# Scores one unit at a time, and three pieces of VectorE's and ScalarE's order moved forward, in a cross-attention and feed-forward kernel

## The chip, the cores and the metric

The kernel runs on one core of a Trainium2 chip. A core has TensorE (PE, matrix products), VectorE (DVE), ScalarE (ACT), GpSimd (POOL) and SyncE (SP, which issues the transfers). Each engine runs its own instruction list in order, and semaphores tie the lists together. The metric is the time of one execution on the device in microseconds (us); lower is better.

## The reference

One transformer block on x of 8 batches x 128 rows x 512 columns. Its core:

```
n = layernorm(x)
q = (n @ Wq + bq)                      # 32 heads of 128
k, v = split(ctx @ Wkv + bkv)          # 8 key/value heads, each for 4 query heads
attn = softmax(q . k / sqrt(128))      # per batch, 128 x 128 per head
x = x + (attn @ v) @ Wo + bo
n = layernorm(x)
y = n @ W_base.T + b_base              # 512 x 512
alpha = softmax(log(prior + eps) + n @ router_W.T + router_b)   # over 4 experts
x = x + y + sum_e alpha_e * (2 * (n @ A_e.T) @ B_e.T)           # adapters of rank 8
```

## The kernel before

All large products are made from values split into a high and a low part (names ending in _hi and _lo), each product as three matmuls: high by high, low by high, high by low. ScalarE makes the high parts by rounding copies (L709), VectorE or GpSimd the low parts as differences (L982 on VectorE, L564 on GpSimd).

The attention is cut into 64 units. Unit u = 8g + b is the four query heads of key/value head g in batch b. A slot of the program belongs to each unit, with some slots before and after: every engine runs `for u in ALL_SLOTS`, u from -8 to 65, and the order of its calls inside one slot is written out by hand. LAST is 56, the first slot of the last head group. In slots 56 to 63 the sums of all heads of one batch after another are finished, so the second layer norm and the feed-forward of batch b follow there, in slots 57 to 65: `turn` is the batch whose normalised rows are transposed in a slot, `mix` the one whose adapter is finished in it, one slot later.

What a unit goes through, with the lines:

- TensorE: scores (L1276, single fp32 matmuls 128x128, four heads, two per head, into score_ps); three slots ahead of its attention's own slot.
- VectorE: neg_max, the row maxima (L1046). ScalarE: exps (L806), four instructions that also give the sums. VectorE: normalise (reciprocal L1057, product L1059) and turn_blocks (L1067, turned), a transposition in 32x32 blocks.
- SyncE: the turned rows go to memory and come back in another order as pt_raw (L450, L455).
- ScalarE: pt_hi (L709). VectorE: pt_lo (pt_low, L982); for the last units GpSimd makes pt_lo.
- TensorE: attend, the product with v (L1212 to L1214 into att_ps). attend(t) waits for pt_lo of unit t and for ot_lo of unit t - 1, and stands in slot t - 1.
- ScalarE: ot_hi (store_ot, L819). VectorE: ot_lo (ot_low, L1072).
- TensorE: project, 12 matmuls with Wo (L1302 into out_ps). VectorE: add_y (L1081) adds them to the rows y.

Per slot TensorE also makes a few of the products for the next head group's queries (qx_ps and qy_ps; 14 sets of six matmuls per group, spread over its eight slots). Results are picked up by store_qx on ScalarE (L797) and store_qy on VectorE (L1095, into q_first, q_one and q_two).

For a finished batch: row statistics (L994, L999, L1002) on VectorE, the reciprocal root by a power on GpSimd (L588), second_norm on VectorE (L1006, into the tile q_one, which is free by then), transposes on TensorE (L1242 into qx_ps), turn_x2 on ScalarE (two copies, q_first and xn_hi), xn_lo on GpSimd, lora_in (L1356), gates (L1122 to L1138), the turning of za and its split into za_stack (store_zat on ScalarE, za_low on VectorE), base products and lora_out, then the last sum (L1196).

Which units are scored in a slot is the list scored_in (L313), which TensorE's loop reads (L1393). A score matmul of unit v waits until the exponentials of unit v - 2 have been made, since score_ps has two halves.

Of the kernel before, what the change touches and what calls it, by code (L numbers as in the profile page):

```python
# [22 lines left out]
B = 8  # L23
# [4 lines left out]
UNITS = G * B  # L28
# [71 lines left out]
def build(nc, x, ctx_t, wq, wk, wv, wo, bq, bk, bv, bo, w_base, b_base, lora_a, lora_b,  # L100
          router_w, router_b, prior, active, out):
    stack = ExitStack()
    with stack:
# [206 lines left out]
        def unit(u):  # L310
            return 0 <= u < UNITS

        def scored_in(u):  # L313

            return [v for v in (u + 3, u + 4) if unit(v)] if u % 2 else []

# [49 lines left out]
        LAST = UNITS - B  # L366
# [340 lines left out]
        def _(act):  # L707
# [180 lines left out]
            for u in ALL_SLOTS:  # L888
# [5 lines left out]
                if w == 0 or u == -1:  # L894
                    for o_group, h in parts[:2]:
                        high_o(o_group, h)
                if unit(u + 3):
                    exps(u + 3)
# [8 lines left out]
                if turn is not None and u >= UNITS:  # L907
                    turn_x2(turn)
                if mix is not None:
                    store_zat(mix)  # L910
# [14 lines left out]
                if u == LAST + 1:  # L925
                    act.wait_ge(az_done, 2)
                    copy(az[:, :, :], qx_ps[:, 1, 0:C * (JR + E_ACT)].rearrange("p (c n) -> p c n", c=C)).then_inc(az_stored, 1)
                if turn is not None and u < UNITS:
                    turn_x2(turn)
# [15 lines left out]
        def _(dve):  # L945
# [209 lines left out]
            def b_low():  # L1155
                rows = slice(JR, 2 * JR)
                dve.wait_ge(bsel_hi, 3)
                minus(b_stack[rows, :], qy_ps[rows, 1, :], b_stack[rows, :].bitcast(F32)).then_inc(bsel_stored, 1)

            for u in ALL_SLOTS:  # L1160
                turn, mix = ffn_batches(u)
                late = u % B == 0
                if unit(u + 1) and pt_early(u + 1):
# [6 lines left out]
                if u == -1:  # L1170
                    pt_low(1)
                if unit(u + 3):
                    normalise(u + 3)
                    turn_blocks(u + 3)
                if unit(u) and projects_first(u):
                    add_y(u)
                if mix is not None:
                    za_low(mix)
                if unit(u + 1):
                    ot_low(u + 1)  # L1180
# [4 lines left out]
                if unit(u) and not projects_first(u):  # L1185
                    add_y(u)
                if LAST <= u < UNITS:
                    dve.wait_ge(y_added, u + 1)
                    row_stats(u - LAST, u - LAST)
                if turn is not None:  # L1190
                    gate_logits(turn)
                if LAST <= u < UNITS:
                    row_aggr(u - LAST, 1, B + u - LAST)
# [4 lines left out]
                if turn is not None and turn < B - 2:  # L1198
                    gate_inputs(turn)
                if LAST <= u < UNITS:  # L1200
                    second_norm(u - LAST)
# [269 lines left out]
```

## Time and profile before

| | us |
|---|---|
| median of 3 runs | 581.08 (580.97 to 582.29) |
| the profiled execution | 580.63 |
| its span, first to last instruction | 578.5 |

Busy in the span: TensorE 567.7 us, VectorE 373.0, ScalarE 328.4, GpSimd 285.2. In the page's 40 slices TensorE is at 9 tenths or more in all but the first, the 36th (506 to 521 us) and the last, and its granted clock is at full speed throughout. A row of a timeline reads: start, duration, engine, line, operation, output <- inputs, shape, count, and in brackets the idle time of the engine just before with what ended it. Records of matmuls overlap each other, because a matmul's own time is longer than the step from one to the next.

### The profile page before, as it was taken

To read this page: it belongs to the slowest core of one execution; us is meant where nothing else is said; L and a number is where in the kernel's file an instruction comes from. 1 tells how busy PE (TensorE), PEld (TensorE's weight loads), DVE (VectorE), ACT (ScalarE), POOL (GpSimd) and SP (SyncE) were. 2 spreads that over 40 slices of the span, in tenths; PEclk is the share of its full clock that TensorE was granted. 3 is DMA by queue.
4 is the path that set the end of the run, shared out by engine and by line. 5 is a ranking of instruction groups with operands and counts; after the bars stand their busy time and mean duration, and the time that the engine had idled before them with its cause. 6 is when DMAs were issued, how large, how long until landed. Compare 5 with 4: busy or idle time off the path is not lost.

```text
span 578.5 us, 8936 instructions
## 1 busy us (share of the span) xinstructions
PE 567.7 (98%) x2782; PEld 472.9 (82%) x2782; DVE 373.0 (64%) x655; ACT 328.4 (57%) x981; POOL 285.2 (49%) x296
## 2 busy tenths in 40 slices
PE   8999999999999999999999999999999999989997
PEld 7888888878887888888888888888888888868885
DVE  3973221366786777667776876686677667877654
ACT  6245476466647655566656466656655566644421
POOL 2467697554766474446424552645274313533331
PEclk9999999999999999999999999999999999999999
DMA  8977745446544553454445445544643546232301
GB/s 288 349 222 208 261 133 213 107 149 183 151 112 127 179 143 92 144 148 147 127 130 167 117 115 150 157 113 118 188 141 83 147 112 200 74 74 56 110 36 56
DMA packets 78258, 84.28 MB, mean 146 GB/s; under 512 B 8434, under 2 KB 51442, under 8 KB 77956
## 3 DMA queue, kind: packets, MB, share of 16 engines
q1 hardware_dynamic: 78212, 83.72, 49.1%
q8 instruction: 23, 0.38, 0.3%
q14 instruction: 23, 0.19, 0.1%
HBM read 54.33 MB, written 29.36 MB: 145 GB/s over the span
## 4 chain that ended last, share of the span: by engine, by line
PE 69%; DVE 5%; ACT 2%; POOL 1%; issue 1%; ACTq 0%; DVEq 0%
PE out_ps L1302 27%; PE score_ps L1276 8%; PE qx_ps L1212 4%; PE qx_ps L1213 4%; PE qx_ps L1214 4%; PE qy_ps L1214 3%; PE qy_ps L1212 3%; PE qy_ps L1213 3%; PE att_ps L1212 2%; PE att_ps L1214 2%; PE att_ps L1213 2%; PE qy_ps L1375 2%; ACT prob L806 1%; PE qy_ps L1382 1%; POOL wo_lo L564 1%
## 5 line engine op out<-in xcount | busy, mean ns | idle before, releaser
L806 ACT ACTIVATE prob<-score_ps,neg_max 128x128 f32<-128x128 f32 x256 | 90.7, 366 | 139.6 <-DVE neg_max L1046 139.6
L564 POOL TENSOR_TENSOR wq_lo<-sum_q,wq_hi 128x256 fp32r<-128x256 f32 x64 | 51.1, 806 | 113.4 <-ACT wq_hi L709 113.4
L1302 PE MATMUL out_ps<-wo_hi,ot_hi 128*128 128x512 f32 x224 | 87.9, 392 | 0.2 <-DVE ot_lo L1072 0.2
L1302 PE MATMUL out_ps<-wo_hi,ot_lo 128*128 128x512 f32 x224 | 87.6, 391 | 0.0
L1302 PE MATMUL out_ps<-wo_lo,ot_hi 128*128 128x512 f32 x224 | 87.2, 389 | 0.0
L564 POOL TENSOR_TENSOR wq_lo<-raw_q,wq_hi 128x256 fp32r<-128x256 f32 x48 | 42.0, 886 | 34.9 <-ACT wq_hi L709 34.9
L982 DVE TENSOR_TENSOR pt_lo<-pt_raw,pt_hi 128x512 fp32r<-128x512 f32 x58 | 54.2, 934 | 6.5 <-ACT pt_hi L709 6.1
L1072 DVE SCALAR_TENSOR_TENSOR ot_lo<-att_ps,bias_v,ot_hi 128x512 fp32r<-128x512 f32 x64 | 46.9, 734 | 11.7 <-ACT ot_hi L819 10.4
L819 ACT ACTIVATE ot_hi<-att_ps,bias_v 128x512 fp32r<-128x512 f32 x64 | 44.9, 702 | 16.1 <-PE att_ps L1214 16.0
L1081 DVE TENSOR_TENSOR y<-out_ps,y 128x512 f32<-128x512 f32 x64 | 43.3, 676 | 16.4 <-PE out_ps L1302 16.4
L806 ACT ACTIVATION_READ_ACCUMULATOR prob<-score_ps,neg_max 128x1 f32 x256 | 51.9, 203 | 0.0
L1212 PE MATMUL qx_ps<-xn_hi,wq_hi 128*128 128x512 f32 x128 | 51.3, 401 | 0.0
L1213 PE MATMUL qx_ps<-xn_lo,wq_hi 128*128 128x512 f32 x128 | 50.2, 392 | 0.0
L1302 PEld LDWEIGHTS out_ps<-wo_hi,ot_hi 128*128 128x128 f32 x224 | 42.1, 188 | 9.9 <-DVE ot_lo L1072 0.6
L1214 PE MATMUL qx_ps<-xn_hi,wq_lo 128*128 128x512 f32 x128 | 50.1, 392 | 0.0
L564 POOL TENSOR_TENSOR wo_lo<-raw_o,wo_hi 128x512 fp32r<-128x512 f32 x28 | 38.2, 1385 | 23.3 <-ACT wo_hi L709 23.3
L1302 PEld LDWEIGHTS out_ps<-wo_hi,ot_lo 128*128 128x128 f32 x224 | 42.0, 188 | 9.4
L1302 PEld LDWEIGHTS out_ps<-wo_lo,ot_hi 128*128 128x128 f32 x224 | 42.1, 188 | 9.2
L1059 DVE TENSOR_TENSOR prob<-prob,inv_sum 128x512 f32<-128x512 f32 x64 | 45.9, 718 | 2.2
L1067 DVE STREAM_TRANSPOSE turned<-prob 128x512 f32<-128x512 f32 x64 | 45.5, 712 | 2.2
L1057 DVE RECIPROCAL inv_sum<-exp_sum 128x4 f32<-128x4 f32 x64 | 11.2, 175 | 54.6 <-ACT prob L806 54.6
L709 ACT ACTIVATE pt_hi<-pt_raw 128x512 fp32r<-128x512 f32 x64 | 40.8, 638 | 5.1 <-DMA pt_raw<-pt_kept 3.9
(202 smaller groups left out, 1349.8 us busy)
## 6 DMA issues: line engine op xcount, KB each, us to landing
pt_kept<-turned SPq DMA_DIRECT2D x256, 64.0 KB, 1.8
pt_raw<-pt_kept SPq DMA_DIRECT2D x64, 256.0 KB, 2.7
raw_q<-in_wq SPq DMA_DIRECT2D x32, 256.0 KB, 3.4
raw_o<-in_wo SPq DMA_DIRECT2D x32, 256.0 KB, 3.3
v_kept<-vst SPq DMA_DIRECT2D x16, 256.0 KB, 4.5
k_kept<-kst SPq DMA_DIRECT2D x12, 256.0 KB, 3.5
ctx_raw<-in_ctx_t SPq DMA_DIRECT2D x8, 256.0 KB, 5.5
raw_v<-in_wv SPq DMA_DIRECT2D x8, 256.0 KB, 5.4
```

What stands on the lines that cost most here:

```text
L564: return nc.gpsimd.tensor_tensor(dst, a, b, ALU.subtract)
L806: last = nc.scalar.activation(prob[:, h, :], score_ps[:, par, h * P:(h + 1) * P], ACT.Exp, bias=neg_max[:, par, h:h + 1], accum_out=exp_su ...
L819: nc.scalar.activation(ot_hi[:, t % 2, :], att_ps[:, :], ACT.Identity, bias=bias_v[:, t // B:t // B + 1]).then_inc(othi_stored, 1)
L982: return nc.vector.tensor_tensor(dst, a, b, ALU.subtract)
L1059: nc.vector.tensor_tensor(prob[:, :, :], prob[:, :, :], inv_sum[:, par, :].unsqueeze(2).to_broadcast([P, H, P]), ALU.mult).then_inc(normed, 1)
L1067: nc.vector.transpose(turned_32[:, :, :, :].rearrange("p c h i -> p h c i"), prob[:, :, :].rearrange("p h (c j) -> p h c j", c=H)).then_in ...
L1072: nc.vector.scalar_tensor_tensor(ot_lo[:, t % 2, :], att_ps[:, :], bias_v[:, t // B:t // B + 1], ot_hi[:, t % 2, :].bitcast(F32), ALU.add, ...
L1212: nc.tensor.matmul(dst, s_hi, m_hi, start=start and i == 0, stop=False, skip_group_check=onto)
L1213: nc.tensor.matmul(dst, s_hi, m_lo, start=False, stop=False, skip_group_check=onto)
L1214: ins = nc.tensor.matmul(dst, s_lo, m_hi, start=False, stop=stop and i == n - 1, skip_group_check=onto)
L1276: ins = nc.tensor.matmul(score_ps[:, v % 2, h * P:(h + 1) * P], q, k_t[g % 2][:, b * P:(b + 1) * P], start=True, stop=True)
L1302: ins = nc.tensor.matmul(out_ps[:, :], s[:, par, cols], m, start=(h == 0 and i == 0), stop=(h == H - 1 and i == 2))
```

## The change

It has four parts. The instructions are the same in kind, shape and number; only their order changes, on TensorE, VectorE and ScalarE. GpSimd's and SyncE's orders stay.

1. scored_in gives one unit, u + 3, in every slot. Before, odd slots scored u + 3 and u + 4, even slots none.
2. In slot -1 VectorE makes ot_lo of unit 0 before it normalises and turns unit 2.
3. In slot 56 VectorE does add_y and the first finished row's statistics before it normalises unit 59, and then second_norm(0) before ot_lo of unit 57. In all slots with a `mix` batch za_low stands ahead of normalise.
4. In slots 58 to 63 (those with `mix`) ScalarE does turn_x2 and store_zat at the head of the slot, ahead of the exponentials.

The diff:

```diff
--- before.py
+++ after.py
@@ -312,7 +312,7 @@
 
         def scored_in(u):
 
-            return [v for v in (u + 3, u + 4) if unit(v)] if u % 2 else []
+            return [u + 3] if unit(u + 3) else []
 
         def pt_early(t):
 
@@ -894,6 +894,9 @@
                 if w == 0 or u == -1:
                     for o_group, h in parts[:2]:
                         high_o(o_group, h)
+                if mix is not None and u < UNITS:
+                    turn_x2(turn)
+                    store_zat(mix)
                 if unit(u + 3):
                     exps(u + 3)
                 if u == -1:
@@ -906,7 +909,7 @@
                         high_o(o_group, h)
                 if turn is not None and u >= UNITS:
                     turn_x2(turn)
-                if mix is not None:
+                if mix is not None and u >= UNITS:
                     store_zat(mix)
                 for g_, i in slot_products(u):
                     if ORDER[g_][i][1] in SUM_X:
@@ -925,7 +928,7 @@
                 if u == LAST + 1:
                     act.wait_ge(az_done, 2)
                     copy(az[:, :, :], qx_ps[:, 1, 0:C * (JR + E_ACT)].rearrange("p (c n) -> p c n", c=C)).then_inc(az_stored, 1)
-                if turn is not None and u < UNITS:
+                if turn is not None and mix is None:
                     turn_x2(turn)
                 if u == LAST - 3:
                     act.wait_ge(base_in, 16)
@@ -1157,9 +1160,14 @@
                 dve.wait_ge(bsel_hi, 3)
                 minus(b_stack[rows, :], qy_ps[rows, 1, :], b_stack[rows, :].bitcast(F32)).then_inc(bsel_stored, 1)
 
+            def first_stats(u):
+
+                dve.wait_ge(y_added, u + 1)
+                row_stats(0, 0)
+                row_aggr(0, 1, B)
+
             for u in ALL_SLOTS:
                 turn, mix = ffn_batches(u)
-                late = u % B == 0
                 if unit(u + 1) and pt_early(u + 1):
                     pt_low(u + 1)
                 if unit(u + 3):
@@ -1169,14 +1177,20 @@
                         store_qy(g, i)
                 if u == -1:
                     pt_low(1)
+                    ot_low(0)
+                if u == LAST:
+                    add_y(u)
+                    first_stats(u)
+                if mix is not None:
+                    za_low(mix)
                 if unit(u + 3):
                     normalise(u + 3)
                     turn_blocks(u + 3)
-                if unit(u) and projects_first(u):
+                if unit(u) and projects_first(u) and u < LAST:
                     add_y(u)
-                if mix is not None:
-                    za_low(mix)
-                if unit(u + 1):
+                if u == LAST:
+                    second_norm(0)
+                if unit(u + 1) and u != -1:
                     ot_low(u + 1)
                 if u == LAST - 3:
                     bias_rows()
@@ -1184,12 +1198,12 @@
                     b_low()
                 if unit(u) and not projects_first(u):
                     add_y(u)
-                if LAST <= u < UNITS:
+                if LAST < u < UNITS:
                     dve.wait_ge(y_added, u + 1)
                     row_stats(u - LAST, u - LAST)
                 if turn is not None:
                     gate_logits(turn)
-                if LAST <= u < UNITS:
+                if LAST < u < UNITS:
                     row_aggr(u - LAST, 1, B + u - LAST)
                 if mix is not None:
                     dve.wait_ge(ffn_done, mix + 1)
@@ -1197,7 +1211,7 @@
                                             ALU.add).then_inc(out_added, 1)
                 if turn is not None and turn < B - 2:
                     gate_inputs(turn)
-                if LAST <= u < UNITS:
+                if LAST < u < UNITS:
                     second_norm(u - LAST)
                 if turn is not None and turn >= B - 2:
                     gate_inputs(turn)
```

VectorE in slot -1, before. ot_lo is unit 0's, prob and turned are unit 2's, the last pt_lo is unit 1's:

```order
L1046 TENSOR_REDUCE neg_max<-score_ps 128x4
L1095 SCALAR_TENSOR_TENSOR q_two_even<-qy_ps,q_two_even 128x512 x2
L982 TENSOR_TENSOR pt_lo<-pt_raw,pt_hi 128x512
L1057 RECIPROCAL inv_sum<-exp_sum 128x4
L1059 TENSOR_TENSOR prob<-prob,inv_sum 128x512
L1067 STREAM_TRANSPOSE turned<-prob 128x4x4x32
L1072 SCALAR_TENSOR_TENSOR ot_lo<-att_ps,bias_v,ot_hi 128x512
```

and after:

```order
L1049 TENSOR_REDUCE neg_max<-score_ps 128x4
L1098 SCALAR_TENSOR_TENSOR q_two_even<-qy_ps,q_two_even 128x512 x2
L985 TENSOR_TENSOR pt_lo<-pt_raw,pt_hi 128x512
L1075 SCALAR_TENSOR_TENSOR ot_lo<-att_ps,bias_v,ot_hi 128x512
L1060 RECIPROCAL inv_sum<-exp_sum 128x4
L1062 TENSOR_TENSOR prob<-prob,inv_sum 128x512
L1070 STREAM_TRANSPOSE turned<-prob 128x4x4x32
```

ot_lo moved over the three instructions of unit 2.

VectorE in slot 56, before. pt_lo and ot_lo are unit 57's, neg_max to turned unit 59's, y to mean_rstd the first finished rows:

```order
L982 TENSOR_TENSOR pt_lo<-pt_raw,pt_hi 128x512
L1046 TENSOR_REDUCE neg_max<-score_ps 128x4
L1095 SCALAR_TENSOR_TENSOR q_two_odd<-qy_ps,q_two_odd 128x512
L1057 RECIPROCAL inv_sum<-exp_sum 128x4
L1059 TENSOR_TENSOR prob<-prob,inv_sum 128x512
L1067 STREAM_TRANSPOSE turned<-prob 128x4x4x32
L1081 TENSOR_TENSOR y<-out_ps,y 128x512
L1072 SCALAR_TENSOR_TENSOR ot_lo<-att_ps,bias_v,ot_hi 128x512
L994 BN_STATS stats<-y 128x6
L999 BN_AGGR mean_rstd<-stats 128x2
L1002 TENSOR_SCALAR mean_rstd<-mean_rstd 128x1
L1006 TENSOR_SCALAR q_one<-y,mean_rstd 128x512
```

and after:

```order
L985 TENSOR_TENSOR pt_lo<-pt_raw,pt_hi 128x512
L1049 TENSOR_REDUCE neg_max<-score_ps 128x4
L1098 SCALAR_TENSOR_TENSOR q_two_odd<-qy_ps,q_two_odd 128x512
L1084 TENSOR_TENSOR y<-out_ps,y 128x512
L997 BN_STATS stats<-y 128x6
L1002 BN_AGGR mean_rstd<-stats 128x2
L1005 TENSOR_SCALAR mean_rstd<-mean_rstd 128x1
L1060 RECIPROCAL inv_sum<-exp_sum 128x4
L1062 TENSOR_TENSOR prob<-prob,inv_sum 128x512
L1070 STREAM_TRANSPOSE turned<-prob 128x4x4x32
L1009 TENSOR_SCALAR q_one<-y,mean_rstd 128x512
L1075 SCALAR_TENSOR_TENSOR ot_lo<-att_ps,bias_v,ot_hi 128x512
```

The sum y and its statistics moved over the reciprocal, prob and turned; q_one now stands directly behind turned and ahead of ot_lo.

ScalarE in slot 58, before. prob is unit 61's, za_stack batch 0's, q_first and xn_hi the transposed rows of batch 1, pt_hi unit 60's:

```order
L806 ACTIVATE prob,exp_sum<-score_ps,neg_max 128x128 x4
L709 ACTIVATE za_stack<-qx_ps 96x128
L819 ACTIVATE ot_hi<-att_ps,bias_v 128x512
L709 ACTIVATE q_first<-qx_ps 128x512
L709 ACTIVATE xn_hi<-qx_ps 128x512
L709 ACTIVATE pt_hi<-pt_raw 128x512
L876 ACTIVATE gates,g_sum<-gates,g_max 128x4
```

and after:

```order
L709 ACTIVATE q_first<-qx_ps 128x512
L709 ACTIVATE xn_hi<-qx_ps 128x512
L709 ACTIVATE za_stack<-qx_ps 96x128
L806 ACTIVATE prob,exp_sum<-score_ps,neg_max 128x128 x4
L819 ACTIVATE ot_hi<-att_ps,bias_v 128x512
L709 ACTIVATE pt_hi<-pt_raw 128x512
L876 ACTIVATE gates,g_sum<-gates,g_max 128x4
```

The two copies of the transposed rows and za_stack moved ahead of the four exponentials and of ot_hi.

## Rows read from the trace of the kernel before

**Rows 1.** The page's first part: busy time, share of span, instructions.

```profile
PE 567.7 (98%) x2782; PEld 472.9 (82%) x2782; DVE 373.0 (64%) x655; ACT 328.4 (57%) x981; POOL 285.2 (49%) x296
```

**Rows 2.** Timeline, TensorE after waits: start us, us, engine, line, operation, count, idle before.

```profile
122.40 0.47 PE L1212 MATMUL att_ps<-pt_hi,v_hi_even 128*128 128x512 f32 x1 [1.06 <-DVE ot_lo L1072]
...
177.00 0.50 PE L1212 MATMUL att_ps<-pt_hi,v_hi_odd 128*128 128x512 f32 x1 [0.39 <-DVE pt_lo L982]
...
231.38 0.50 PE L1212 MATMUL att_ps<-pt_hi,v_hi_even 128*128 128x512 f32 x1
...
510.48 0.33 PE L1242 MATMUL qx_ps<-ident,q_one 128*128 128x128 f32 x1 [1.10 <-DVE q_one L1006]
...
518.99 0.33 PE L1242 MATMUL qx_ps<-ident,q_one 128*128 128x128 f32 x1 [0.52 <-DVE q_one L1006]
...
523.18 0.38 PE L1356 MATMUL qx_ps<-az,q_first 128*128 128x36 f32 x2 [0.50 <-issue]
```

**Rows 3.** Timeline, VectorE around the first attentions.

```profile
120.91 0.71 DVE L1067 STREAM_TRANSPOSE turned<-prob 128x512 f32<-128x512 f32 x1
121.55 0.71 DVE L1072 SCALAR_TENSOR_TENSOR ot_lo<-att_ps,bias_v,ot_hi 128x512 fp32r<-128x512 f32 x1
...
128.47 0.68 DVE L982 TENSOR_TENSOR pt_lo<-pt_raw,pt_hi 128x512 fp32r<-128x512 f32 x1
...
135.36 1.22 DVE L982 TENSOR_TENSOR pt_lo<-pt_raw,pt_hi 128x512 fp32r<-128x512 f32 x1
```

**Rows 4.** Timeline, ScalarE around the first attentions.

```profile
119.25 0.68 ACT L819 ACTIVATE ot_hi<-att_ps,bias_v 128x512 fp32r<-128x512 f32 x1
...
127.46 0.63 ACT L709 ACTIVATE pt_hi<-pt_raw 128x512 fp32r<-128x512 f32 x1 [1.29 <-DMA pt_raw<-pt_kept]
```

**Rows 5.** Chain that ended last, in order of time: start us, us, what.

```profile
140.31 1.78 PE score_ps L1276 x16
```

**Rows 6.** Timeline, TensorE, attention of unit 3 and scores of two units.

```profile
136.65 0.48 PE L1212 MATMUL att_ps<-pt_hi,v_hi_even 128*128 128x512 f32 x1
...
140.15 1.95 PE L1276 MATMUL score_ps<-k_even,q_two_even 128*128 128x128 f32 x16
141.85 0.48 PE L1212 MATMUL qx_ps<-xn_hi,wq_hi 128*128 128x512 f32 x1
142.17 0.39 PE L1213 MATMUL qx_ps<-xn_lo,wq_hi 128*128 128x512 f32 x1
142.40 0.40 PE L1214 MATMUL qx_ps<-xn_hi,wq_lo 128*128 128x512 f32 x1
```

**Rows 7.** Timeline, GpSimd around slot 56.

```profile
501.31 3.00 POOL L564 TENSOR_TENSOR xn_lo<-sum_q,xn_hi 128x512 fp32r<-128x512 f32 x2
507.10 1.27 POOL L564 TENSOR_TENSOR pt_lo<-pt_raw,pt_hi 128x512 fp32r<-128x512 f32 x1 [2.79 <-ACT pt_hi L709]
509.29 0.56 POOL L588 TENSOR_TENSOR mean_rstd<-mean_rstd,minus_half 128x1 f32<-128x1 f32 x1 [0.92 <-DVE mean_rstd L1002]
```

**Rows 8.** Timeline, VectorE in slots 55 and 56.

```profile
501.45 1.69 DVE L982 TENSOR_TENSOR pt_lo<-pt_raw,pt_hi 128x512 fp32r<-128x512 f32 x1 [0.53 <-ACT pt_hi L709]
...
509.88 0.55 DVE L1006 TENSOR_SCALAR q_one<-y,mean_rstd 128x512 f32<-128x512 f32 x1 [0.68 <-POOL mean_rstd L588]
```

**Rows 9.** Timeline, VectorE, one slot from normalised rows to the next.

```profile
536.37 0.54 DVE L1006 TENSOR_SCALAR q_one<-y,mean_rstd 128x512 f32<-128x512 f32 x1
...
539.08 0.18 DVE L1057 RECIPROCAL inv_sum<-exp_sum 128x4 f32<-128x4 f32 x1 [1.57 <-ACT prob L806]
...
541.75 0.68 DVE L1081 TENSOR_TENSOR y<-out_ps,y 128x512 f32<-128x512 f32 x1
...
544.83 0.54 DVE L1006 TENSOR_SCALAR q_one<-y,mean_rstd 128x512 f32<-128x512 f32 x1
```

**Rows 10.** Timeline, TensorE, transposes of a late row block.

```profile
568.17 0.33 PE L1242 MATMUL qx_ps<-ident,q_one 128*128 128x128 f32 x1 [0.33 <-DVE q_one L1006]
```

**Rows 11.** Timeline, ScalarE, the copy behind those transposes.

```profile
568.86 0.60 ACT L709 ACTIVATE q_first<-qx_ps 128x512 f32<-128x512 f32 x1 [1.88 <-PE qx_ps L1242]
```

## The prediction

> **What bounds the kernel now.** I read the first part of the page, then every idle stretch of TensorE in its timeline, then the timelines of the engines named as releasers there. The first view shows TensorE busy for 98% of the span [rows 1]: only its waits, and changes in what it must do, can move the time. Matmul records of 128x512 start 0.23 us apart and last 0.39 to 0.40 (142.17 and 142.40 [rows 6]), so an idle time shown as x delays the next matmul by about x + 0.16. By that rule the waits near the change are [rows 2]: the first attention matmul of unit 1 at 122.40 (1.22, for ot_lo), that of unit 9 at 177.00 (0.55, for pt_lo), the transposes of the first two finished row blocks at 510.48 (1.26) and 518.99 (0.68, both for the normalised rows q_one), and the adapter's first product at 523.18 (0.66). At the attention of a later group's second unit (231.38, with four more like it) no idle is printed, but the record lasts 0.50 where its neighbours last 0.39, so I count 0.11 each. They come to some 5 us in all; the sum below asks what stands in their place. Units and slots are counted from 0, as in the code. All times are in the clock of the kernel before, so a gain in an early place shifts everything behind it unless I say that it is given back.
>
> **Part 1, first attention.** ot_lo(0) is made at 121.55, behind the reciprocal, the scaling and the turning of unit 2 (turned starts at 120.91) [rows 3]. Its input ot_hi ends at 119.25 + 0.68 = 119.93 [rows 4]. Moved ahead, it could start there, 1.6 us earlier, which is more than the 1.22 that TensorE waits: the wait at 122.40 goes. What is late next is unit 2. Its turned rows now stand behind ot_lo (0.71), but slot -1 also scores one unit fewer, 1.78/2 = 0.89 us [rows 5] (the first scores of a pair stay, the second moves to the next slot), so what follows in that slot, ot_hi(0) too, may come up to 0.89 earlier. Together turned ends 0.2 us earlier. From there the rows go to memory and back, and pt_hi(2) starts at 127.46 [rows 4], 5.84 after turned ended: now about 127.3. It lasts 0.63 and pt_lo(2) 0.68, so pt_lo(2) ends near 128.5 where it ended at 128.47 + 0.68 = 129.15 [rows 3]. VectorE's work for the next slot hangs on that instruction (maxima, exponentials, turning, then pt_lo of unit 3, which ended at 135.36 + 1.22 = 136.58 [rows 3], with the attention of unit 3 starting at 136.65 [rows 6], without slack). So VectorE comes to unit 3 only 0.65 earlier and TensorE cannot be more than that ahead: of 1.22 I take 0.6. Bounds: 0, if the round trip eats all, and 1.22.
>
> **Part 2, scores one by one.** Before, odd slots score two units in 16 matmuls and even slots none; now each slot scores one in 8. The matmuls are the same in number, and 32 times more often TensorE changes from a product to scores and back. One such group starts at 140.15 and the second product after it at 142.17 [rows 6]: 2.02 us, of which the chain gives 1.78 to the scores [rows 5] and 0.23 is one product's step, which leaves 0.01. The first product, at 141.85, is recorded with 0.48 where others have 0.39, so the upper bound is 0.09 each. That is 0 to 2.9 us for 32; I take 0.4, near the chain's figure. In return the first unit of a group, whose attention falls in an odd slot, has 0.89 less of scores in front of it. Its ot_hi and ot_lo are made that much earlier, and it is these that the second unit's attention waits for at the five places of 0.11: I take them as gone, 0.55. Unit 9 waited for pt_lo; of its 0.55 I take 0.3, since its rows were turned in a slot where nothing moves much. Bounds of the two together: 0 and 1.1. A loss there I exclude, since the unit's own scores, maxima and exponentials come at most one slot later than before, three slots ahead of its attention.
>
> **Part 3, the first finished row.** In slot 56 add_y, statistics and mean now come before the normalising of unit 59, and second_norm(0) before ot_low(57). The reciprocal root between them is GpSimd's, and GpSimd's order is unchanged: the power, 0.56 us, stands behind pt_lo(58), which runs from 507.10 for 1.27 [rows 7], so it cannot end before 508.4 to 508.9 whatever VectorE does, unless pt_lo(58) itself comes earlier. It hangs on unit 58's rows, turned in slot 55; there and in slot 56 TensorE has one unit of scores less in front of the work that feeds VectorE, so up to 0.7 earlier is possible. With that the rows end at 508.6, without it at 509.4; before, they ended at 509.88 + 0.55 = 510.43 [rows 8]. But ot_lo(57), which stood ahead of the statistics, is now queued behind second_norm(0) on VectorE. With its 0.7 it ends at 509.3 (or 510.1), and the attention of unit 58 waits for it (attend waits for ot_lo of the unit before): TensorE will be idle there for 2 to 3 us, having arrived early with 0.89 less to score. The transposes then follow the attention at once, so the wait at 510.48 becomes one for ot_lo. Net, the products behind come 0.5 earlier (or 0.3 later), with 0.89 of scores still owed until slot 58.
>
> **Part 4, turned rows ahead of exponentials.** In slots 58 to 63 ScalarE now waits for the transposes and copies them (q_first, xn_hi, za_stack) before the exponentials. That ends the wait at 523.18. But the queue behind the waiting copies is the exponentials, whose sums VectorE needs for the normalising, and behind that, on VectorE, stand ot_lo, add_y, the statistics and the next second_norm, whose rows feed the next transposes. It is a closed loop. Before, its period was 536.37 + 0.54 = 536.91 to 544.83 + 0.54 = 545.37, that is 8.46: 2.17 to the reciprocal at 539.08 (maxima, then 1.57 for the exponentials), 2.67 to add_y at 541.75, 3.62 to the end of the next normalised rows [rows 9]. Now the exponentials wait for transposes and copies instead: 0.05 to the transposes, 0.69 to the first copy (568.17 to 568.86 [rows 10, 11]), 1.11 for two copies of 0.60 that overlap a little and a short one, 1.54 for the exponentials, then 2.3 (2.67 without the small difference za_lo, 32x128, which now comes earlier; I estimate 0.3 for it, between the 0.18 of the reciprocal and the 0.54 of whole rows) and 3.62. Sum 9.3. From rows(0) at 508.6, rows(1) come at about 517.8 and their transposes at 518.4 (before: 518.99, so 0.6 gained there); then 9.3 each gives 527.7, 537.0, 546.3 for rows(2) to (4), where before rows(4) came at 545.37. The transposes of row block 4 would be 0.9 later by this, or 0.5 if I count from where TensorE had reached them. From slot 61 on TensorE has more work per slot and both kernels run alike to the end. With rows(0) at 509.4 all of this is 0.8 later. So parts 3 and 4 together: +0.6, between 0.2 and 1.6.
>
> **Sum.** -0.6 (part 1), +0.4 -0.55 -0.3 (part 2), +0.6 (parts 3 and 4): -0.45. The profiled execution took 580.63 (span 578.5 and 2.13 around it), the median of the runs is 581.08; the sum gives 580.2 on the former and 580.6 on the latter. I say 580.5, since the runs lie closer to their lowest, 580.97, than to 582.29.
>
> **Rivals.**
> A, the forecast, about the same: 579.3 to 582.1; the bounds of parts 1 and 2 give -1.2, and a first attention that gains nothing with rows(0) at 509.4 gives +1.6.
> B, TensorE leads through slots 57 to 60 and the loop does not bind. For it: the waits at 510.48, 518.99 and 523.18 are real and TensorE is the bound elsewhere; against it: the loop's terms are rows, not guesses. Then the new waits before the transposes do not occur, and the 0.6 of slot 58 and the 0.66 of 523.18 are kept beside the 1.05 of parts 1 and 2: a gain of 2.3, 578.8.
> C, slower, by contention. VectorE's scaling of the probabilities now comes soon after ScalarE's xn_hi, and so does GpSimd's xn_lo, two of which took 3.00 at 501.31 [rows 7]. When both ran at once, pt_lo took 1.69 at 501.45 [rows 8] where it otherwise takes 0.68 [rows 3]: 1.0 more. In slots 58 to 60 the loop would take 1.0 more each time: +3, so 583.6. It decides if xn_lo still runs when the reciprocal ends. By my loop the reciprocal ends 0.2 to 0.45 after xn_lo does, so no, but with little to spare. The Trainium skill says as much of such pairs ("SBUF — State Buffer", "Who interferes with whom"): a VectorE instruction with two inputs in SBUF contends with a GpSimd instruction that reads SBUF, and whichever comes later is blocked. By that rule the scaling would wait for the rest of xn_lo if it came first, the sum that of C; if xn_lo has ended, the sum stays that of A. The row of 1.69 agrees in size.
> D, slower, by transitions: 0.09 for each of 32 changes, 2.9, with nothing gained at the first attention: 581.08 + 2.9 - 0.85 + 0.6 = 583.7.
>
> **Numbers.** A change under 0.3% (1.7 us) can hardly be told from none. A 0.60, B 0.24, C 0.10, D 0.06. A reaches beyond -0.3% a little when part 1 and 2 give all (0.04) and past +0.3% hardly. Faster 0.27, same 0.58, slower 0.15. The range takes in B with some margin and stops short of C and D: 578.0 to 582.6.
>
> **What the profile would show.** Right, part 1: no idle before unit 1's attention, at most some tenths before units 2 and 3. Part 2: score groups of 8 in each slot, with products 0.23 apart right behind. Part 3: TensorE idle 2 to 3 us before unit 58's attention, released by ot_lo, VectorE idle before the first q_one, released by GpSimd's power. Part 4: rows q_one 9 to 9.5 apart in slots 57 to 60, TensorE idle before the transposes there, none before the adapter's product of slot 58. Wrong: rows 8.0 to 8.5 apart (B), the scaling of probabilities at 1.5 or more in those slots (C), products after scores 0.32 apart with the span longer by 2 (D), or a slot length other than before in the middle of the kernel.

## The result and the profile after

The changed kernel takes 583.92 us (median of 6 runs, 582.61 to 584.86); the kernel before, run beside it, took 581.03 (580.07 to 582.91). The ratio is 1.0047, 95% interval 1.0027 to 1.0066: about 2.7 us slower. The forecast was 580.5, no change; the range ended at 582.6, and the slower side had a chance of 0.15.

First the page of the changed kernel: busy time by engine, and the granted clock in 40 slices of 14.6 us (tenths of full speed).

```profile
PE 569.3 (98%) x2782; PEld 475.1 (82%) x2782; DVE 370.2 (64%) x655; ACT 327.9 (56%) x981; POOL 288.2 (49%) x296
PEclk9999999999999999999999999999999999979999
```

The shares are close to those of before [rows 1], and the span is 582.4 against 578.5. What is new is a 7 among the nines in the clock. The windows of that place (stretch, busy time of each engine with its instructions, then granted clock, share of the DMA engines, GB/s):

```profile
500.00:506.00 6.00, 6.00 (x33) 4.96 (x33) 4.80 (x10) 2.27 (x11) 3.18 (x3) 1.00 0.35 76
506.00:509.80 3.80, 0.59 (x2) 0.01 (x1) 1.63 (x4) 0.58 (x1) 1.78 (x2) 0.85 0.33 71
509.80:512.00 2.20, 2.18 (x8) 1.80 (x8) 0.63 (x2) 1.69 (x9) 0.00 (x0) 0.50 0.48 119
512.00:515.00 3.00, 3.00 (x9) 2.40 (x8) 2.74 (x5) 2.52 (x6) 1.38 (x2) 0.50 0.15 32
515.00:520.00 5.00, 5.00 (x30) 4.37 (x29) 3.00 (x11) 0.39 (x2) 1.72 (x2) 0.95 0.34 87
```

TensorE is idle from about 506.6 to 509.8. During that the clock falls, and the engine then works at 0.50, the 1.2 GHz level, until a little past 515. The timeline of TensorE after its waits, in the order of the program:

```profile
129.67 0.50 PE L1226 MATMUL att_ps<-pt_hi,v_hi_even 128*128 128x512 f32 x1 [0.99 <-DVE pt_lo L985]
...
509.82 0.76 PE L1226 MATMUL att_ps<-pt_hi,v_hi_odd 128*128 128x512 f32 x1 [3.23 <-DVE ot_lo L1075]
510.39 0.63 PE L1227 MATMUL att_ps<-pt_lo,v_hi_odd 128*128 128x512 f32 x1
510.81 0.63 PE L1228 MATMUL att_ps<-pt_hi,v_lo_odd 128*128 128x512 f32 x1
...
530.97 0.33 PE L1256 MATMUL qx_ps<-ident,q_one 128*128 128x128 f32 x1 [0.22 <-DVE q_one L1009]
...
549.71 0.33 PE L1256 MATMUL qx_ps<-ident,q_one 128*128 128x128 f32 x1 [1.13 <-DVE q_one L1009]
```

All the waits of [rows 2] are gone: unit 1, unit 9, the groups' second units, the transposes, the adapter. In their place stand one before unit 2's attention (129.67), one of 3.23 before unit 58's, after which matmuls follow 0.42 apart and not 0.23, and three before transposes (530.97, one like it 9.4 later, and 549.71). These are idle times as shown; the prediction counts 0.16 more for each. VectorE and GpSimd in slots 56 and 57 say what the 3.23 is, VectorE first, then GpSimd:

```profile
504.59 0.15 DVE L1005 TENSOR_SCALAR mean_rstd<-mean_rstd 128x1 f32<-128x1 f32 x1
...
505.59 0.71 DVE L1070 STREAM_TRANSPOSE turned<-prob 128x512 f32<-128x512 f32 x1
508.47 0.55 DVE L1009 TENSOR_SCALAR q_one<-y,mean_rstd 128x512 f32<-128x512 f32 x1 [2.17 <-POOL mean_rstd L588]
508.93 0.75 DVE L1075 SCALAR_TENSOR_TENSOR ot_lo<-att_ps,bias_v,ot_hi 128x512 fp32r<-128x512 f32 x1
...
506.66 1.26 POOL L564 TENSOR_TENSOR pt_lo<-pt_raw,pt_hi 128x512 fp32r<-128x512 f32 x1 [3.48 <-ACT pt_hi L709]
507.88 0.56 POOL L588 TENSOR_TENSOR mean_rstd<-mean_rstd,minus_half 128x1 f32<-128x1 f32 x1
```

The mean and variance were there at 504.74. GpSimd held the power back until 507.88, behind pt_lo(58), which waited for rows from memory (by way of ScalarE's pt_hi). VectorE stood 2.17 us idle with ot_lo(57) queued behind q_one, though its input ot_hi(57) had been there since 504.29. Before, ot_lo(57) ran ahead of the statistics and of the wait for the power [rows 7, 8]:

```profile
507.47 0.73 DVE L1072 SCALAR_TENSOR_TENSOR ot_lo<-att_ps,bias_v,ot_hi 128x512 fp32r<-128x512 f32 x1
```

Where the time went, by the start of the same matmuls in both traces (after less before): 1.16 us ahead at the projection of unit 56; 1.40 behind at the attention of unit 58, with one unit's scores fewer done by then; 2.61 behind at the projection of unit 58; 3.98 behind at that of unit 61; 3.93 at the end (579.24 against 575.31). Slots 57 to 60 lost 5.1 us: 3.8 between the projections of units 56 and 58, 1.4 from there to that of unit 61. (The profiled execution of the changed kernel took 584.52, somewhat over the median.) The projections of units 58 and 61, the two of before first:

```profile
519.62 0.48 PE L1302 MATMUL out_ps<-xn_hi,ot_hi 128*128 128x512 f32 x1
...
546.36 0.47 PE L1302 MATMUL out_ps<-xn_hi,ot_hi 128*128 128x512 f32 x1
...
522.23 0.48 PE L1316 MATMUL out_ps<-xn_hi,ot_hi 128*128 128x512 f32 x1
...
550.34 0.48 PE L1316 MATMUL out_ps<-xn_hi,ot_hi 128*128 128x512 f32 x1
```

### The profile page after: what moved, and what is told of

It reads as the page before. It is cut to its first block, busy times and chain, and to the rows that moved or that the text cites. A ratio compares the mean times of both kernels' runs of the same rounds, so it can differ in the third digit from the quotient of the medians.

```text
span 582.4 us, 8936 instructions
## 1 busy us (share of the span) xinstructions
PE 569.3 (98%) x2782; PEld 475.1 (82%) x2782; DVE 370.2 (64%) x655; ACT 327.9 (56%) x981; POOL 288.2 (49%) x296
## 4 chain that ended last, share of the span: by engine, by line
PE 84%; DVE 6%; DMA 4%; ACT 3%; issue 1%; SPq 1%; POOL 0%; ACTq 0%; DVEq 0%
PE out_ps L1316 26%; PE score_ps L1290 8%; PE qx_ps L1228 5%; PE qx_ps L1227 5%; PE qx_ps L1226 5%; PE att_ps L1226 4%; PE att_ps L1228 4%; PE att_ps L1227 4%; PE qy_ps L1228 3%; PE qy_ps L1227 3%; PE qy_ps L1226 3%; PE score_ps L1226 2%; PE score_ps L1227 2%; PE score_ps L1228 2%; DMA pt_kept<-turned 2%; ACT prob L806 2%
## 5 line engine op out<-in xcount | busy, mean ns | idle before, releaser
L564 POOL TENSOR_TENSOR wq_lo<-sum_q,wq_hi 128x256 fp32r<-128x256 f32 x64 | 53.1, 837 | 117.3 <-ACT wq_hi L709 117.2
L564 POOL TENSOR_TENSOR wq_lo<-raw_q,wq_hi 128x256 fp32r<-128x256 f32 x48 | 43.3, 912 | 35.1 <-ACT wq_hi L709 35.1
L985 DVE TENSOR_TENSOR pt_lo<-pt_raw,pt_hi 128x512 fp32r<-128x512 f32 x58 | 49.5, 853 | 6.3 <-ACT pt_hi L709 5.7
L1226 PE MATMUL qx_ps<-xn_hi,wq_hi 128*128 128x512 f32 x128 | 53.0, 414 | 0.0
L1062 DVE TENSOR_TENSOR prob<-prob,inv_sum 128x512 f32<-128x512 f32 x64 | 47.1, 736 | 2.2
L1049 DVE TENSOR_REDUCE neg_max<-score_ps 128x4 f32<-128x512 f32 x64 | 43.5, 680 | 2.5 <-PE score_ps L1290 2.5
```

What stands on the lines that cost most here:

```text
L564: return nc.gpsimd.tensor_tensor(dst, a, b, ALU.subtract)
L985: return nc.vector.tensor_tensor(dst, a, b, ALU.subtract)
L1062: nc.vector.tensor_tensor(prob[:, :, :], prob[:, :, :], inv_sum[:, par, :].unsqueeze(2).to_broadcast([P, H, P]), ALU.mult).then_inc(normed, 1)
L1226: nc.tensor.matmul(dst, s_hi, m_hi, start=start and i == 0, stop=False, skip_group_check=onto)
```

## The experiments

Each ran in five rounds beside the kernel before, whose median is given with it. Names: theory W, the loss comes from the wait in slot 57 and the low clock behind it; theory L, it comes from the loop of part 4. One execution of each version was traced, and times said to be of a trace are of that one.

**second_norm(0) back behind ot_low(57)**

```diff
-                if u == LAST:
-                    second_norm(0)
                 if unit(u + 1) and u != -1:
                     ot_low(u + 1)
+                if u == LAST:
+                    second_norm(0)
```

> The changed kernel with one call moved: second_norm(0) again behind ot_low(57) on VectorE. Theory W (the loss is made in slot 57: ot_lo(57) queued behind second_norm(0), which waits for GpSimd's power behind pt_lo(58); TensorE idles 3.6 us and its clock then falls to half for over 5 us): the attention of unit 58 then waits only for pt_lo(58), which ended at 507.92, so the idle falls from 3.6 to about 1.8 us, the clock stays full or falls for a shorter time, rows(0) still come at about 509.0, the loop then gives rows(1) at 518.3 instead of 519.95. Time 581 to 582.5, that is 1.5 to 3 us under the changed kernel's 583.9. Theory L (the loss is the loop of part 4, 9.37 us per slot against 8.46, whatever happens in slot 57): no more than 0.5 us gained, 583.4 to 583.9.

Measured: 580.18 (before 580.88), ratio 0.9986 (0.9976 to 0.9997). Two adjacent calls exchanged, and 3.7 us are back by the medians, more than expected. TensorE in slot 57:

```profile
506.55 0.47 PE L1226 MATMUL att_ps<-pt_hi,v_hi_odd 128*128 128x512 f32 x1 [0.48 <-DVE ot_lo L1075]
```

The wait is 0.48 and the clock stays at 1.00. From unit 56's projection to the end this trace takes 74.39 us, the changed kernel's 79.42, before's 74.33. Some of that is chance: the traced execution, 578.95, is one of the fastest of twelve, and in it pt_hi(58) started 5.75 us after unit 58's rows were turned, not 7.4, at a place that the edit does not touch. Theory W holds; L as the only cause is refuted, since the three waits before transposes are all still here (0.24, 0.22 and 1.13 as shown).

**GpSimd's power ahead of pt_lo(58)**

```diff
+                if u == LAST:
+                    power(0, 1, 5)
                 if unit(u + 2) and u >= LAST:
                     pt_low(u + 2)
-                if LAST <= u < UNITS:
+                if LAST < u < UNITS:
                     power(u - LAST, 1, 4 + u - LAST + 1)
```

> The changed kernel with GpSimd's power for the first finished rows ahead of pt_lo(58) in slot 56. Theory W: the power ends at about 505.3, second_norm(0) runs right behind turned at 506.2 to 506.8, ot_lo(57) ends at 507.5, and the attention of unit 58 is left waiting for pt_lo(58) until 507.9 to 508.0: idle about 1.8 us instead of 3.6, the clock full or low for a shorter time, rows(0) 2.2 us earlier, so the loop starts earlier by about 2 us. Time 579.5 to 581.5. Theory L: the loop runs at 9.37 per slot all the same from where it starts; it would gain at most what rows(0) gain, and if TensorE leads slot 57 nothing: 583 to 584.

Measured: 580.39 (before 580.88), 0.9994 (0.998 to 1.0008). Here VectorE's order is the changed one, and only what it waited for comes early:

```profile
508.09 0.47 PE L1228 MATMUL att_ps<-pt_hi,v_hi_odd 128*128 128x512 f32 x1 [1.18 <-DVE ot_lo L1077]
```

1.18 instead of 3.23, clock 1.00, though here too pt_hi(58) was early (5.8 us after turning). So it was GpSimd's queue that held ot_lo(57), by way of VectorE's.

**TensorE kept busy in the wait**

```diff
                     lora_select()
+                    for n in range(3):
+                        scores(u + 3, n == 2)
```

(scores(60) is computed four times in all and reported once, by the last.)

> The changed kernel with 24 more score matmuls in slot 57: the scores of unit 60 are computed four times instead of once, the three repetitions in the idle stretch before the attention of unit 58 (about 2.7 us of added TensorE work; the values are the same). Theory W in its clock part: with TensorE busy there the granted clock stays at 1.0, the matmuls of slot 57 run at 0.23 instead of 0.43, and the time falls by 2 to 3 us to about 581 to 582, though work was added. If the idle alone costs and not the clock: unchanged at 583.9, or up to 0.5 more.

Measured: 581.29 (before 580.88), 1.0006 (0.9997 to 1.0015): 2.6 us faster than the changed kernel with 24 matmuls more.

```profile
506.07 2.84 PE L1290 MATMUL score_ps<-k_odd,q_two_odd 128*128 128x128 f32 x24
509.13 0.47 PE L1226 MATMUL att_ps<-pt_hi,v_hi_odd 128*128 128x512 f32 x1 [0.22 <-DVE ot_lo L1075]
```

and the window around it:

```profile
505.00:510.00 5.00, 4.78 (x32) 3.92 (x33) 2.78 (x5) 0.95 (x3) 1.78 (x2) 1.00 0.25 54
```

Unit 58's attention still waits for ot_lo(57) and starts nearly as late (9.67 after unit 56's projection, 10.00 in the changed kernel), but the clock stays at 1.00. Unit 58's projection:

```profile
518.97 0.48 PE L1317 MATMUL out_ps<-xn_hi,ot_hi 128*128 128x512 f32 x1
```

From unit 58's attention to its projection that is 9.84 us, in the changed kernel 12.41: the low clock alone costs 2.57. From unit 56's projection to unit 58's it takes 19.51, the changed kernel 22.41, before 18.64. The six runs of the changed kernel agree: mean granted clocks of 0.997, 0.997, 0.994, 0.993, 0.992 and 0.992 go with 582.61, 583.01, 583.68, 584.16, 584.52 and 584.86.

**ScalarE's order of before**

```diff
-                if mix is not None and u < UNITS:
-                    turn_x2(turn)
-                    store_zat(mix)
                 if unit(u + 3):
                     exps(u + 3)
...
-                if turn is not None and mix is None:
+                if turn is not None and u < UNITS:
                     turn_x2(turn)
```

(store_zat goes back to its place too.)

> The changed kernel with ScalarE's order of before (exponentials first, turn_x2 and za_stack later in the slot); everything else as changed. Theory L: the loop goes back to about 8.5 us per slot, the waits before the transposes in slots 59 to 61 (0.39, 0.38, 1.30) go: 2 to 4 us gained, 580 to 582. Theory W: the idle of 3.6 us and the low clock of slot 57 stay, and only the loop's share comes back, of which the wait before the adapter's first product (0.67 before) is lost again: 1 to 2 us gained, 582 to 583.

Measured: 581.27 (before 580.88), 1.0006 (0.9995 to 1.0017), 2.6 under the changed kernel; theory W had said 1 to 2, theory L 2 to 4. In slots 57 to 62 no wait before transposes or the adapter is left. The projections of units 58 and 61:

```profile
521.05 0.48 PE L1313 MATMUL out_ps<-xn_hi,ot_hi 128*128 128x512 f32 x1
...
546.94 0.47 PE L1313 MATMUL out_ps<-xn_hi,ot_hi 128*128 128x512 f32 x1
```

Slots 58 to 60 take 25.89 us and not 28.11, so 2.2 of the 2.6 are the loop's. The idle before unit 58 is 2.00 here, with its rows back from memory earlier (5.8 us after turning, against 7.4), and the low clock lasts from 509.8 to 513.2. L is a second cause beside W.

**Part 3 alone on the kernel before**

```diff
+                if u == LAST:
+                    add_y(u)
+                    first_stats(u)
                 if unit(u + 3):
                     normalise(u + 3)
                     turn_blocks(u + 3)
...
+                if u == LAST:
+                    second_norm(0)
                 if unit(u + 1):
                     ot_low(u + 1)
```

(first_stats and the three limits as in the change.)

> The kernel before with only VectorE's new order in slot 56 (add_y and statistics ahead of normalise, second_norm(0) ahead of ot_low(57)). Theory W (the loss is made in slot 57, by ot_lo(57) behind second_norm(0), which waits for GpSimd's power behind pt_lo(58), and by the low clock after the idle): the attention of unit 58 waits for ot_lo until about 510; as two units are scored in slot 57 here, TensorE is idle for about 2.3 us there instead of 3.6, the old wait of 1.26 before the transposes goes, and the clock falls for some 4 to 5 us, which costs about 2.5: 2.5 to 4 us slower than before, 583.5 to 585. Theory L (the loss is part 4's loop): within 1 us of before, 580.5 to 582.

Measured: 580.85 (before 580.87), 1.0001 (0.999 to 1.0011). A miss by 2.5 us or more for theory W. It lies in the range of theory L, but the trace shows what W said of slot 57:

```profile
510.15 0.47 PE L1222 MATMUL att_ps<-pt_hi,v_hi_odd 128*128 128x512 f32 x1 [2.07 <-DVE ot_lo L1072]
```

and a window of what follows:

```profile
512.00:514.00 2.00, 2.00 (x6) 1.51 (x6) 1.76 (x4) 2.00 (x7) 0.05 (x1) 0.50 0.27 99
```

The wait and the low clock are there (0.50 from 511.5 to 514.9), and from unit 56's projection to unit 58's this trace takes 20.20 us, before 18.64. But the old waits of 1.26, 0.68 and 0.66 [rows 2] are all gone; I had counted only the first. Slots 58 to 60 give 0.7 back, and 0.7 more came at units 8 to 12, where this edit moves nothing. The same order, with za_low early, costs about 2.5 us once units are scored one by one (the kernel with ScalarE's order of before, 581.27, against parts 1 and 2 alone, 578.81, below). What fits this, though no run separates it: in slot 57 TensorE then has 8 score matmuls less to do in the wait, and parts 1 and 2 leave less old waiting to take away (in their trace, of the three only 0.36 as shown before the adapter).

**Part 4 alone, first ScalarE's order only, then with za_low early**

```diff
+                if mix is not None and u < UNITS:
+                    turn_x2(turn)
+                    store_zat(mix)
                 if unit(u + 3):
                     exps(u + 3)
...
```

(The later calls of the two are left to the other slots, as in the change.)

> The kernel before with only ScalarE's new order in slots 58 to 63 (transposed rows and za_stack ahead of the exponentials; za_low stays where it was on VectorE). Theory L: the loop closes at 9.4 to 9.7 us per slot (0.3 more than in the changed kernel, since za_low stands in it again) from rows(0) at 510.43: rows(4) at 547.5 to 549 instead of 545.37, no low clock anywhere: 2 to 3.5 us slower, 583 to 584.5. Theory W: the same sign but less, as the wait at 523.18 (0.67) goes: 1 to 2.5 slower, 582 to 583.5. Not slower would refute the loop.

Measured: 589.38 (before 580.87), 1.0129 (1.0108 to 1.0149). Far outside both expectations. TensorE before the adapter's first product:

```profile
524.87 0.38 PE L1359 MATMUL qx_ps<-az,q_first 128*128 128x36 f32 x2 [1.74 <-issue]
```

That product waits for za_low of the batch before, which VectorE still did behind normalise, and so behind the delayed exponentials. It waits so in three slots (1.74, 1.75 and 1.75). The clock fell too, which I had expected nowhere: to 0.50 from 525.4 to 528.8 and from 539.1 to 542.5, behind the first and the second of the three, but not behind the third. With the change's other half added:

```diff
+                if mix is not None:
+                    za_low(mix)
                 if unit(u + 3):
                     normalise(u + 3)
                     turn_blocks(u + 3)
-                if mix is not None:
-                    za_low(mix)
```

> The kernel before with ScalarE's new order in slots 58 to 63 and with za_low ahead of normalise on VectorE, as the change has the two. ScalarE's order alone took 589.4; its trace shows the adapter's first product, which waits for za_low of the batch before, 1.74 us late in three slots, as za_low there stood behind the exponentials that the order delays. Theory L: with za_low early these waits go and the loop runs at 9.4 per slot from rows(0) at 510.4: 582.5 to 583.5, about 2 us above before. If the 1.74 stay, another wait made them: 588 to 590.

Measured: 582.43 (before 580.63), 1.0026 (1.0011 to 1.004), 1.8 slower, as the loop said. In its trace the last normalised rows of the loop end at 538.44 and 547.81, 9.37 apart, and the transposes wait for both:

```profile
538.49 0.33 PE L1245 MATMUL qx_ps<-ident,q_one 128*128 128x128 f32 x1 [1.08 <-DVE q_one L1009]
...
547.86 0.33 PE L1245 MATMUL qx_ps<-ident,q_one 128*128 128x128 f32 x1 [1.09 <-DVE q_one L1009]
```

The early za_low is worth 7 us here, and my prediction named it only as 0.3 us off the loop.

**Parts 1 and 2 alone**

```diff
-            return [v for v in (u + 3, u + 4) if unit(v)] if u % 2 else []
+            return [u + 3] if unit(u + 3) else []
...
                     pt_low(1)
+                    ot_low(0)
...
-                if unit(u + 1):
+                if unit(u + 1) and u != -1:
                     ot_low(u + 1)
```

> The kernel before with only the first two parts: scores of one unit in each slot, ot_lo(0) ahead of normalise(2) in slot -1. The changed kernel's trace shows 1.2 us gained by the projection of unit 56, all of it in units 8 to 49 (-1.04 at units 8 and 9, -0.12 to -0.15 at each later group) after 0.4 lost by unit 2. If that is what these parts do: 579.5 to 580.2, 1 us under before. If the score split costs what my upper bound said, 582 to 584. The waits of slots 57 to 60 stay as before.

Measured: 578.81 (before 580.63), 0.9962 (0.9948 to 0.9976): 1.8 faster, a little more than expected. A cost of 0.09 per transition, the upper bound, is refuted.

**ot_lo(0) between normalise and turn_blocks**

In the changed kernel the scaling of unit 2 was slow (VectorE, then GpSimd beside it):

```profile
119.34 0.74 DVE L1075 SCALAR_TENSOR_TENSOR ot_lo<-att_ps,bias_v,ot_hi 128x512 fp32r<-128x512 f32 x1
120.20 1.51 DVE L1062 TENSOR_TENSOR prob<-prob,inv_sum 128x512 f32<-128x512 f32 x1
121.75 0.71 DVE L1070 STREAM_TRANSPOSE turned<-prob 128x512 f32<-128x512 f32 x1
...
119.87 3.00 POOL L564 TENSOR_TENSOR wo_lo<-raw_o,wo_hi 128x512 fp32r<-128x512 f32 x2 [1.44 <-ACT wo_hi L709]
```

The edit was tried on parts 1 and 2 alone, and on the changed kernel with second_norm(0) and ScalarE's order both undone:

```diff
                     pt_low(1)
-                    ot_low(0)
                 if unit(u + 3):
                     normalise(u + 3)
+                    if u == -1:
+                        ot_low(0)
                     turn_blocks(u + 3)
```

> The changed kernel with second_norm(0) behind ot_low(57) again and with ScalarE's order of before: what is left is scores one by one, ot_lo(0) first, the first row's add_y and statistics early, za_low early. Undoing the first alone gave 580.2; the loop's waits that it still showed are 0.41 + 0.39 + 1.29 = 2.1 us. Theories W and L together: the two add, 578 to 579, that is 2 to 3 under before. If they overlap (a wait for the adapter's product or for the transposes comes back in their place): 579.5 to 580.5.

Both undone: 578.12 (before 580.87), 0.9944 (0.9929 to 0.9958). The two add. Against the version with ScalarE's order alone undone (581.27) only the two calls in slot 56 differ, and the wait before unit 58 is 0.68 and not 2.00, though pt_hi(58) started later after turning (6.7 us against 5.8). That exchange is shown again, then, without the luck of the first.

> As the kernel with both undone, and ot_lo(0) in slot -1 between normalise and turn_blocks of unit 2, not ahead of both. In the changed kernel the product prob of unit 2 took 1.51 us instead of 0.69, beside GpSimd's wo_lo (3.00 for two from 119.87), and unit 2's attention waited 1.15 us. Theory: prob then starts at about 119.6, before wo_lo, takes 0.69, turned ends at 121.6 instead of 122.46 and the wait before unit 2's attention falls from 1.15 to 0.3 or less, while the first wait stays gone: 0.8 us less than with both undone, 577.3 to 578.3. If prob is still at 1.5 or ot_lo now waits, no gain.

With ot_lo(0) between: 576.57 (before 580.87), 0.9924 (0.9912 to 0.9936), the fastest version, 4.3 us under before and 7.3 under the changed kernel. VectorE, GpSimd and TensorE there:

```profile
119.62 0.69 DVE L1059 TENSOR_TENSOR prob<-prob,inv_sum 128x512 f32<-128x512 f32 x1
120.23 0.74 DVE L1072 SCALAR_TENSOR_TENSOR ot_lo<-att_ps,bias_v,ot_hi 128x512 fp32r<-128x512 f32 x1
120.89 0.70 DVE L1067 STREAM_TRANSPOSE turned<-prob 128x512 f32<-128x512 f32 x1
...
119.95 2.78 POOL L564 TENSOR_TENSOR wo_lo<-raw_o,wo_hi 128x512 fp32r<-128x512 f32 x2 [1.44 <-ACT wo_hi L709]
...
129.00 0.50 PE L1224 MATMUL att_ps<-pt_hi,v_hi_even 128*128 128x512 f32 x1 [0.24 <-DVE pt_lo L982]
```

prob starts before wo_lo and takes 0.69, and the wait before unit 2 is 0.24 and not 0.99. That is some 0.8 of the 1.55 us between the two versions. The rest seems to go with the clock: three of the six runs with both undone have a mean granted clock over the whole run of 0.995 or 0.996 and took 578.51 to 579.51; the other three, at 0.999 or more, took 576.76 to 577.74; the five runs here are all at 0.998 or more.

> The kernel before with scores of one unit in each slot, and ot_lo(0) between normalise and turn_blocks of unit 2; nothing else. The kernel with both undone and this place of ot_lo took 576.57, 4.3 under before. If the early add_y, statistics and za_low are worth what they removed there (waits of 1.26, 0.68 and 0.67, less the new 1.25 before unit 58), this one lies 1.0 to 1.5 above it, 577.6 to 578.2. If those early steps give nothing: 576.6.

Measured: 577.24 (before 580.63), 0.9935 (0.9915 to 0.9956). 1.6 under parts 1 and 2 with ot_lo ahead of both. It stands 0.7 above the fastest, in separate runs whose intervals overlap: whether the early statistics and za_low are worth anything stays open.

**Unit 58's low half on VectorE** (on the fastest version)

```diff
-            return t != 1 and t <= LAST + 1
+            return t != 1 and t <= LAST + 2
...
-                if unit(u + 2) and u >= LAST:
+                if unit(u + 2) and u > LAST:
                     pt_low(u + 2)
```

> The kernel with both undone and ot_lo between (576.57), with the low half of unit 58's rows made by VectorE at the head of slot 57 (0.69) and not by GpSimd (1.27). What its trace still shows in slot 57 is 1.25 us before unit 58's attention, for GpSimd's pt_lo. If only the length counts, 0.6 gained: 576.0. If VectorE then makes it later, behind ot_lo and second_norm, which waits for GpSimd's power: nothing gained or up to 1 us lost, 576.5 to 577.5.

Measured: 577.42 (before 580.63), 0.9935 (0.9913 to 0.9958). No gain: the wait before unit 58's attention is 1.45 where it was 0.89. By unit 58's projection the two traces are even again (18.08 us from unit 56's, and 18.06). The two longest of its six runs, 578.23 and 578.59, are those with a mean granted clock of 0.996.

## Why the prediction was wrong

**The step that failed** is part 3's "Net, the products behind come 0.5 earlier (or 0.3 later)", and with it the term of +0.6 for parts 3 and 4, which measured +5.1 in the profiled execution. The mechanism ahead of it was read rightly: GpSimd's power behind pt_lo(58), ot_lo(57) behind second_norm(0), TensorE idle "for 2 to 3 us". It was 3.23. But I counted that idle stretch as time only, and did not ask what it does to what comes after: TensorE came back at 0.50 of its clock, 2.57 us by the run that kept it busy. The trace of before has its granted clock at full speed throughout and its longest idle there is 1.10, so it could not have shown this; the term stood at nothing, and the range had no room for it. The position was too early as well: the first normalised rows ended at 509.02, which with the 1.16 us of lead is 510.18 in the clock of before, against 508.6 or 509.4 forecast. I let pt_lo(58) come up to 0.7 earlier than the rest, and it came 0.7 later relative to the rest, as its trip through memory took 7.4 us and not 6.7. With the clock kept up, slot 57 still lost 0.9 (19.51 against 18.64), where the forecast had a gain of 0.5 or a loss of 0.3.

**Part 4** was sized well: a loop of 9.3 was forecast, and 9.37 measured in the changed kernel (its last two steps; the first two took 10.9 and 11.0) and with part 4 alone. Its waits come to 2.1 us, counted as in the prediction. Alone, with za_low, it costs 1.8.

**Part 1** failed by its sum: -0.6 was forecast and +0.4 came by unit 3's attention (0.2 of it stood there already at unit 0's, which came 0.65 earlier with 0.89 of scores still to do). The wait of 1.22 went, but TensorE then waited 1.15 before unit 2's attention and 0.19 before unit 3's, where I had "some tenths". The step that failed is "Together turned ends 0.2 us earlier". It ended 0.84 later, at 122.46, because prob took 1.51 beside wo_lo. That is the mechanism of rival C, at a place where I had not looked for it; in slots 58 to 60, where I had, prob took 0.69. In the seven traces where prob started 0.33 after wo_lo it took 1.51, in the seven where it started 0.33 before, 0.69. The Trainium skill's rule of the shared read path ("SBUF — State Buffer", "Who interferes with whom") is that the instruction that comes later waits for the other. These traces agree.

**Part 2** was better than forecast: about -1.6 against -0.45. The transitions cost nothing that can be seen: a whole head group takes 53.87 us against 53.98 (unit 26's projection to unit 34's), so the gain of 0.11 per group stands in full. At units 8 and 9 all of unit 9's wait went, and another 0.5 by unit 11's attention. Not all of this need be part 2's: the trace of part 3 alone, which scores as before, gained 0.7 there too.

So -1.05 for parts 1 and 2 came out at -1.16 in this trace, by two errors of opposite sign: that the sum was right is luck.

## What to carry to other kernels

Before an instruction that waits for another engine is moved forward on an in-order engine, look at what stands behind it there, and at what stands ahead of the producer on its own engine; exchanging two calls was worth 3.7 us here, and 3.2 in the second pair. An idle stretch of the busiest engine can cost more than its length: price what follows at either clock level (0.23 and 0.42 per matmul here). And when a two-input VectorE instruction is moved by half a microsecond, look at what GpSimd runs at the new time.

## What was not expected of the hardware

The clock did not follow the length of the idle alone. In the traces it fell to 0.50 with 3.23, 2.07 and 2.00 us of idle before unit 58's attention, and stayed at 1.00 with 1.45, 1.18, 0.89 and 0.48. But in the kernel with both undone it fell with 0.68:

```profile
506.00:507.00 1.00, 1.00 (x4) 0.40 (x4) 0.97 (x3) 0.55 (x1) 0.37 (x1) 1.00 0.00 0
507.00:508.00 1.00, 0.32 (x2) 0.05 (x1) 0.60 (x1) 0.00 (x0) 1.00 (x2) 1.00 0.15 32
508.00:509.00 1.00, 1.00 (x3) 0.59 (x3) 0.55 (x2) 0.00 (x0) 0.41 (x1) 0.59 0.65 140
509.00:510.00 1.00, 1.00 (x6) 0.95 (x5) 0.59 (x1) 0.37 (x3) 0.00 (x0) 0.50 0.45 98
```

The version that differs from it only in slot -1 kept 1.00 with 0.89 of idle at the same place. The low clock lasted 3 to 4 us in these cases and over 6 in the changed kernel.

Nor is it fixed by the kernel: executions of one program differ. The mean granted clock of a whole execution is 0.998 or more in all 75 of the kernel before that ran beside the experiments and in all 11 that kept TensorE busy. It is 0.997 or less in all of the changed kernel, in 9 of 11 of part 3 alone, in 3 of 6 with both undone, and in 4 of 12 each of the two versions whose traces show 0.48 and 1.18 of idle with the clock at 1.00. In each of these mixed cases every execution with the lower mean took longer than any of the others. So a trace in which the clock stays up does not say that it always does. Where it fell in the executions that were not traced, and what decides, is not shown.
